# The last two feed-forward parts of a two-layer attention kernel: five banks, activations from the banks, second products part by part

## The chip, the cores and the metric

The kernel runs on one core of a Trainium2 chip. The metric is the device time of one execution in microseconds, the median of several; lower is better. The core has a matrix engine (TensorE, PE in the rows; its weight loads are PEld), a vector engine (VectorE, DVE), an activation engine (ScalarE, ACT), GpSimd (POOL) and SyncE (SP), each of which runs its own list of instructions in order and waits on semaphores. PSUM has eight banks of 512 float32 columns for 128 partitions; matrix products land there and DVE or ACT takes them out.

## The reference

The input is x, four sequences of 512 rows by 128, and a context of 154 rows by 96 for each. Two transformer layers follow each other. Each has attention of the sequence to itself, attention to the context and a feed-forward part, all with a normalisation before and the residual added after:

```
x = attn(norm(x), norm(x)) + x          # phase 0 of layer 0, phase 3 of layer 1
x = attn(norm(x), context) + x          # phase 1, phase 4
layer 0: x = gelu(norm(x) @ w1 + b1) @ w2 + b2 + x             # phase 2
layer 1: a, gate = split(norm(x) @ Wp + bp)                    # phase 5
         x = (a * gelu(gate)) @ Wf + bf + x
```

Layer 0 has 16 heads of 8, layer 1 has 16 heads of 64. The feed-forward part has 512 hidden columns. In the second layer it is gated: 1024 columns are computed, 512 for the gate and 512 for the linear side. All products are float32.

## The kernel before

The work is a list of numbered steps g. At each g every engine does what a planner (`timetable`, L141) put there: the regular work of an attention (scores, maximum, exponentials, normalising, transposes, products with the values) goes at fixed distances, and everything else is a job in a half step, `jobs[2 * g]` or `jobs[2 * g + 1]`. PE does a job in its place in step g; DVE or ACT (function `taker`, L303) takes its result out of the bank, an even job in the same step and an odd one at the start of the next.

An attention of the second layer for one sequence is a run. The order of the runs (`RUNS`, L48) ends with the context attention of sequences 1, 2 and 3: runs 13, 14 and 15. A run of the context attention has four units of four slots, one slot for a step. A slot costs PE the scores (L983), the transposes of the probabilities (L1006, L1010) and a product with the values (L1031, at the end of a unit also L1036); ACT four exponentials (L1130) and two copies (L1148, L1151); DVE the maximum (L1386), the sum (L1401), the reciprocal (L1403) and two scalings (L1406, L1409). Scores lie in the four banks `ps_a`, transposed probabilities in the two banks `ps_b`, the attention's output in `ps_o`; all jobs of this part of the program share the one bank `ps_g`. With one bank each product waits until the product before it has been taken out (`BEFORE`, L329).

At the end of a run its output is copied (L1448), transposed (job `y`, L877) and added to x (L1281). Then the sequence is normalised: statistics (L1340), variance (L1346, L1349), a power on POOL (L713), the scaling (L1358), transposes (job `ln`, L740) and ACT's eviction to `h_t` (L1183). The feed-forward part of a sequence (`mlp`, L247) is then: four gate products of 512 columns (`gate`, L894), each taken by DVE, which adds the bias and writes `hidden` (L1240); one Gelu of ACT over all 2048 columns of `hidden` in place (L1228); four linear products (`lin`, L894), each taken by DVE, which adds the bias and multiplies by the part of `hidden` (L1246); two second products (`out`, L801), each for half of the rows over all four parts, behind a wait for the last `lin`, each added to x by DVE (L1271). SP then stores the sequence (L667). A float32 product is two passes on PE, so one product of 512 columns shows as two matmuls, one of the two `out` as sixteen.

In the planner's result the last slot is in step 411. Before that step's end stand the gate and lin products of sequence 1 (steps 396 to 405), its two `out` (406, 407), the `y` of sequence 2 (the second half of step 408), its normalisation on DVE in steps 409 to 411 and its `ln` job at 412. Its gates are at 414 and 415, the Gelu at 416, lins at 417 and 418, outs at 419, all in `ps_g`, between the value products of run 15, the last of which is in step 418. The `y` of sequence 3 is at 420 behind them, its normalisation in 421 to 423, its `ln` at 424, gates at 426 and 427 in four banks (`ps_g` and three of `ps_a`), Gelu 428, lins 429 and 430, outs 431.

## Time and profile before

| | us |
|---|---|
| median of 3 runs | 1209.2 (1207.89 to 1211.21) |
| the profiled execution | 1210.8 |
| its span in the trace | 1209.0 |
| PE busy in the span | 1130.8 (94%) |
| DVE busy | 846.4 (70%) |
| ACT busy | 782.9 (65%) |
| mean granted clock of TensorE | 0.984 of full |

The span is from the first instruction to the last landing; the profiled execution's own time is 1.8 us above it. Shares are means over very unlike stages: what the end of the program waits for is read from the end alone.

### The profile page before, as it was taken

The page shows a single profiled execution, that of the slowest core. Times are in us where ns is not written, and L with a number is a line of the kernel's source. Part 1 is how long each engine was busy: PE and PEld are TensorE (multiplying, and loading weights), DVE is VectorE, ACT ScalarE, POOL GpSimd, SP SyncE. Part 2 cuts the span into 40 slices and gives each one's busy share as a digit, 9 for nine tenths or more (in the row PEclk, how much of TensorE's full clock was granted, in tenths as well). Part 3 has the DMA queues.
Part 4 walks back from the last instruction along what each step waited for, and adds up shares of the span by engine and source line. Part 5 has one row for each costly group of instructions (what it writes and reads, how often), then busy time and mean ns, then how long its engine had stood idle before and what let it go on. Part 6 is the DMA issues. An engine that isn't in the chain of part 4 may idle for free.

```text
span 1209.0 us, 20007 instructions
## 1 busy us (share of the span) xinstructions
PE 1130.8 (94%) x7168; PEld 580.8 (48%) x7168; DVE 846.4 (70%) x1828; ACT 782.9 (65%) x1772; POOL 105.0 (9%) x171
## 2 busy tenths in 40 slices
PE   4799999999898898999999999989999999998976
PEld 2334343445454444555544654445455456554533
DVE  4888889856573586666776786756757686886753
ACT  3277767777657576677577666766757775775530
POOL 6110111111122010000000000000000000000000
PEclk9999999999999999999999999999999999998998
DMA  3312231213300000000000000000000000000000
GB/s 100 98 42 53 59 81 37 81 29 85 85 19 2 1 1 1 2 1 1 1 1 1 2 1 1 1 1 10 1 1 1 1 1 2 1 1 1 10 0 18
DMA packets 17481, 25.10 MB, mean 21 GB/s; under 512 B 5352, under 2 KB 9448, under 8 KB 17000
## 3 DMA queue, kind: packets, MB, share of 16 engines
q1 hardware_dynamic: 15912, 22.00, 7.0%
q0 software_dynamic: 1472, 1.82, 0.5%
q8 instruction: 59, 0.97, 0.3%
q14 instruction: 38, 0.31, 0.1%
HBM read 7.72 MB, written 1.05 MB: 7 GB/s over the span
## 4 chain that ended last, share of the span: by engine, by line
PE 81%; DVE 8%; ACT 6%; issue 2%; POOL 1%; DMA 1%; SPq 0%; ACTq 0%; DVEq 0%; POOLq 0%
PE ps_a L983 14%; PE ps_o L1027 10%; PE ps_g L768 9%; PE ps_o L959 7%; PE ps_b L997 6%; PE ps_a L938 4%; PE ps_b L915 4%; PE ps_o L1031 4%; PE ps_g L778 3%; PE ps_g L801 3%; PE ps_g L894 3%; PE ps_g L872 3%; PE ps_b L1006 2%; DVE neg L1375 2%; PE ps_a L915 2%
## 5 line engine op out<-in xcount | busy, mean ns | idle before, releaser
L1386 DVE TENSOR_REDUCE neg_max<-ps_a 128x2 f32<-128x1024 f32 (+1 forms) x192 | 207.3, 1080 | 105.2 <-PE ps_a L983 105.1
L1103 ACT ACTIVATE p_t<-ps_a 128x512 f32<-128x512 f32 (+1 forms) x384 | 207.8, 593 | 93.5 <-PE ps_a L938 91.0
L1148 ACT ACTIVATE p_t<-ps_b 128x512 f32<-128x512 f32 x320 | 177.8, 602 | 89.9 <-PE ps_b L997 41.2
L983 PE MATMUL ps_a<-k,q 64*128 64x512 f32 (+1 forms) x1024 | 198.3, 484 | 2.4 <-ACT p L1127 2.4
L1127 ACT ACTIVATE p<-ps_a,neg_max 128x512 f32<-128x512 f32 x256 | 175.2, 702 | 2.7 <-DVE neg_max L1386 2.3
L997 PE MATMUL ps_b<-ident_r,p_r 128*128 128x128 f32 x1024 | 129.6, 271 | 0.1
L997 PEld LDWEIGHTS ps_b<-ident_r,p_r 128*128 128x128 f32 x1024 | 98.7, 141 | 61.2 <-issue 55.9
L768 PE MATMUL ps_g<-h_t,w 128*128 128x512 f32 x214 | 123.6, 660 | 4.3 <-DVE q_parts L1329 2.8
L983 PEld LDWEIGHTS ps_a<-k,q 64*128 64x128 f32 x1024 | 76.0, 187 | 101.6 <-issue 85.3
L1027 PE MATMUL ps_o<-p_t,v 128*64 128x512 f32 x512 | 124.4, 607 | 0.0
L1397 DVE TENSOR_SCALAR p<-p,r_sum 128x512 f32<-128x512 f32 x256 | 117.5, 501 | 4.5
L1375 DVE TENSOR_REDUCE neg<-ps_b 128x1 f32<-128x512 f32 x171 | 112.3, 684 | 10.1 <-PE ps_b L915 9.3
L915 PE MATMUL ps_b<-k,q 64*128 64x512 f32 (+1 forms) x341 | 104.4, 426 | 4.3 <-DVE neg L1375 2.3
L938 PE MATMUL ps_a<-q,k 64*128 64x512 f32 x384 | 101.5, 432 | 1.6 <-DMA q<-few_rows 0.9
L713 POOL TENSOR_TENSOR rstd<-var_eps,minus_half 128x4 f32<-128x4 f32 x24 | 25.0, 1043 | 803.2 <-DVE var_eps L1349 803.2
L1130 ACT ACTIVATE p<-ps_a,neg_max 128x154 f32<-128x154 f32 x256 | 79.0, 402 | 23.5 <-DVE neg_max L1386 23.3
L959 PE MATMUL ps_o<-p_t,v_own 128*32 128x256 f32 x1024 | 83.9, 400 | 1.8 <-issue 1.0
L915 PEld LDWEIGHTS ps_b<-k,q 64*128 64x128 f32 x341 | 48.2, 193 | 60.6 <-issue 41.8
L1166 ACT ACTIVATE q<-ps_g 128x512 f32<-128x512 f32 x64 | 38.7, 605 | 56.8 <-PE ps_g L768 56.6
L1173 ACT ACTIVATE v<-ps_g 128x512 f32<-128x512 f32 x48 | 28.7, 598 | 65.8 <-PE ps_g L778 62.8
L915 PE MATMUL ps_a<-k,q 64*128 64x512 f32 (+1 forms) x171 | 65.3, 422 | 1.7 <-DVE neg L1375 1.7
L1031 PE MATMUL ps_o<-p_t,v 128*128 128x512 f32 x128 | 66.6, 601 | 0.0
(154 smaller groups left out, 1500.3 us busy)
## 6 DMA issues: line engine op xcount, KB each, us to landing
q<-q_parts SPq DMA_DIRECT2D x128, 64.0 KB, 2.1
k<-k_parts SPq DMA_DIRECT2D x64, 64.0 KB, 2.0
w<-wimg_dram SPq DMA_DIRECT2D x2, 1024.0 KB, 5.1
k<-k_parts SPq DMA_DIRECT2D x64, 19.2 KB, 1.8
w<-wimg_dram SPq DMA_DIRECT2D x1, 1088.0 KB, 5.3
xs<-x_dram POOLq DMA_DIRECT2D x4, 256.0 KB, 4.2
out_dram<-xs SPq DMA_DIRECT2D x4, 256.0 KB, 2.2
w<-wimg_dram SPq DMA_DIRECT2D x1, 960.0 KB, 5.1
```

Of the source, the lines that this page charges most:

```text
L768: return pe.matmul(bank[:, 0:nk], W(f"w{kind}{a}", col, col + 128, rows), src[:, 0:nk], start=True, stop=True)
L915: last = pe.matmul(bank_max(n)[:, nk * v:nk * v + nk], q0[r % 2][64 * e:64 * e + 64, 2 * g4 + pp, 128 * t:128 * t + 128], k0[r % 2][64 * e ...
L938: pe.matmul(ps_a[:, bank_exp(r, n), :], k0[r % 2][64 * e:64 * e + 64, 2 * g4 + pp, 128 * kt:128 * kt + 128], q0[r % 2][64 * e:64 * e + 64, ...
L959: last = pe.matmul(ps_o[32 * j:32 * j + 32, cols], v0[a][:, q % 2, kt, col:col + 32], p_t[:, n % NPT, j, cols], start=gi == 0 and kt == 0 ...
L983: last = pe.matmul(ps_a[:, 2 * (n % 2) + e, nk * pp:nk * pp + nk], q1[64 * e:64 * e + 64, par, pp, 128 * i:128 * i + 128], k1[64 * e:64 * ...
L997: last = pe.transpose(ps_b[:, e, 128 * kt:128 * kt + 128].bitcast(F32R), p_r[:, n % NP, e, 128 * kt:128 * kt + 128], ident_r[:])
L1027: last = pe.matmul(ps_o[row:row + 64, :], v1[:, at % NV, kt, row:row + 64], p_t[:, 2 * par + e, kt, :], start=kt == 0, stop=kt == QT - 1)
L1103: act.activation(p_t[0:kn, m % NPT, 2 * pp + e, :], ps_a[0:kn, bank_exp(r, n), :], ACT.Exp).then_inc(exp0_done[e], 1)
L1127: last = act.activation(part, bank, ACT.Exp, bias=minus_max, scale=1.0, accum_out=row_sum[:, n % NR, e, 0:1])
L1148: act.activation(p_t[:, 2 * par + half, :, cols], ps_b[:, half, :].rearrange("k (n q) -> k n q", n=4), ACT.Copy).then_inc(pt_copied, 1)
L1375: dve.tensor_reduce(neg0[:, m % 2, u, e, pp:pp + 1], bank_max(n), AX.X, ALU.max, negate=True).then_inc(max0_done[e], 1)
L1386: dve.tensor_reduce(neg_max[:, n % NR, :, 0:np_], ps_a[:, banks, 0:np_ * nk].rearrange("q e (p k) -> q e p k", p=np_), AX.X, ALU.max, nega ...
```

## The change

The last two feed-forward parts, of sequences 2 and 3 (`LATE`), are no longer placed by the planner's `mlp` but by a list of jobs from step 412 on. Their gate products lie in `ps_g` or the fourth bank of `ps_a` and in the first three banks of `ps_a`, their lin products in the four banks of `ps_a`. ACT takes each gate product itself, as a Gelu with the bias of 512 columns from the bank to `hidden`; DVE takes each lin product once its own gate is there. The second product is one job over all 512 rows: part m of `hidden` is used as soon as `lin` m is taken, and DVE adds it to x in one instruction. Products in `ps_a` wait until all exponentials are done. Besides, all `y` jobs but the last are placed before any normalisation or feed-forward part of the second layer.

The places that follow by the planner's arithmetic: nothing differs before step 404. The `y` of sequence 2 goes to 404 (from 408), and sequence 1's last two lins to 405 and 406 (from 404 and 405), its outs to 407 and 408 (from 406 and 407); the normalisation of sequence 2 is in steps 405 to 407, its `ln` at 409. The list gives for sequence 2: gate 0 at 412, gates 1 and 2 at 413, gate 3 at 414; `y` of sequence 3 and then lin 0 at 419, lins 1 and 2 at 421, `ln` of sequence 3 and then lin 3 at 422, the second product at 423; then for sequence 3 gates at 423 to 425, lins to 427, the second product at 427.

```diff
--- before.py
+++ after.py
@@ -48,6 +48,7 @@
 RUNS = [(a, q) for a in range(2) for q in range(NQ)] + [(2, 0), (2, 1), (3, 0), (2, 2), (2, 3), (3, 1), (3, 2), (3, 3)]
 PHASE_OF = [0, 1, 3, 4]
 FIRST_1 = 2 * NQ
+LATE = [(5, q) for _, q in RUNS[-2:]]
 
 
 
@@ -274,16 +275,33 @@
         for q in range(NQ):
             joins[1, q] = ends[q]
             ready[2, q] = norm(3, q, mlp(2, q, norm(2, q, ends[q])))
-        for r in range(FIRST_1, len(RUNS)):
-            a, q = RUNS[r]
-            n = PHASE_OF[a]
+        for r in range(FIRST_1, len(RUNS) - 1):
             at = start[r] + QT * (units(r) + 1) + LAG_C + 1
             for t in range(QT if is_own(r) else 1):
                 at = place(at, ("y", r, t))
-            joins[n, q] = at + 1
-            ready[a + 1, q] = norm(n + 1, q, at + 1)
-            if a == 3:
+            joins[PHASE_OF[RUNS[r][0]], RUNS[r][1]] = at + 1
+        for r in range(FIRST_1, len(RUNS) - 1):
+            a, q = RUNS[r]
+            ready[a + 1, q] = norm(PHASE_OF[a] + 1, q, joins[PHASE_OF[a], q])
+            if a == 3 and (5, q) not in LATE:
                 mlp(5, q, ready[a + 1, q])
+
+        (_, q1), (_, q2) = LATE
+        assert ready[4, q1] <= end
+        x = 2 * end
+        for more, job in ((0, ("gate", 5, q1, 0)), (2, ("gate", 5, q1, 1)), (1, ("gate", 5, q1, 2)), (1, ("gate", 5, q1, 3)),
+                          (10, ("y", len(RUNS) - 1, 0)), (1, ("lin", 5, q1, 0)), (3, ("lin", 5, q1, 1)), (1, ("lin", 5, q1, 2)),
+                          (1, ("ln", 5, q2)), (1, ("lin", 5, q1, 3)), (1, ("out", 5, q1, 1)),
+                          *((1, (kind, 5, q2, m)) for kind in ("gate", "lin") for m in range(4)), (1, ("out", 5, q2, 1))):
+            x += more
+            while x in jobs:
+                x += 1
+            jobs[x] = job
+            if job[0] == "y":
+                joins[4, q2] = x // 2 + 1
+                norms[5, q2] = x // 2
+            if job[0] == "out":
+                joins[5, job[2]] = x // 2 + 1
         late = [r for r in range(FIRST_1, len(RUNS)) if ready[RUNS[r]] > first_q[r]]
         last = max(list(joins.values()) + [x // 2 for x in jobs]) + 3
         return (late[0] if late else None), start, joins, norms, sorted(jobs.items()), gelus, last
@@ -304,12 +322,17 @@
 
     if job[0] in ("ln", "mt", "back"):
         return "act"
+    if job[0] == "gate" and job[1:3] in LATE:
+        return "act"
     return "act" if job[0] == "fold" or job[0] in "qv" and job[1] >= FIRST_1 else "dve"
 
 
 BANK = {job: 0 for _, job in JOBS}
-for _m in range(4):
-    BANK["gate", 5, NQ - 1, _m] = BANK["lin", 5, NQ - 1, _m] = _m
+for _key in LATE:
+    for _m in range(4):
+
+        BANK["lin", *_key, _m] = _m or 4
+        BANK["gate", *_key, _m] = _m or (0 if _key == LATE[0] else 4)
 
 
 
@@ -804,6 +827,12 @@
             def mlp_result(bank, n, q, half):
 
                 a = PHASES[n][1]
+                if (n, q) in LATE:
+                    for m in range(4):
+                        wait_taken(pe, ("lin", n, q, m))
+                        for t in range(QT):
+                            last = result(bank, hidden[:, m, :], W(f"w2_{a}", 128 * m, 128 * m + 128), t, m == 0, m == 3)
+                    return last
                 if half == 0:
 
                     if a == 0:
@@ -825,7 +854,7 @@
 
                     for e in range(2):
                         pe.wait_ge(exp0_done[e], first_step0(NQ))
-                if kind == "gate" and job[1] == 5 and BANK[job]:
+                if BANK[job] and job[1] == 5 and kind in ("gate", "lin"):
 
                     pe.wait_ge(exp_ready, first_slot(len(RUNS)))
                 if kind == "ln":
@@ -1172,6 +1201,13 @@
                         act.wait_ge(o_filled, at - NV + 1)
                     act.activation(v1[:, at % NV], bank[:].rearrange("k (t n) -> k t n", t=4),
                                    ACT.Copy).then_inc(taken["act"], 1)
+                elif kind == "gate":
+                    n, q, m = job[1:]
+
+                    before = ("out", *LATE[0], 1) if (n, q) == LATE[1] else ("out", 5, RUNS[-3][1], 1)
+                    wait_filled(act, before)
+                    act.activation(hidden[:, m, :], bank_of(job), ACT.Gelu, bias=W("b1_1", 4 + m, 5 + m),
+                                   scale=1.0).then_inc(taken["act"], 1)
                 elif kind == "fold":
                     e, half = job[1:]
 
@@ -1241,8 +1277,11 @@
                                              ALU.add).then_inc(taken["dve"], 1)
                 if kind == "lin":
                     n, q, m = job[1:]
-
-                    dve.wait_ge(gelu_done, GELU_INDEX[n, q])
+                    if (n, q) in LATE:
+                        wait_taken(dve, ("gate", n, q, m))
+                    else:
+
+                        dve.wait_ge(gelu_done, GELU_INDEX[n, q])
                     return dve.scalar_tensor_tensor(out=hidden[:, m, :], in0=bank, scalar=W("b1_1", m, m + 1),
                                                     in1=hidden[:, m, :], op0=ALU.add,
                                                     op1=ALU.mult).then_inc(taken["dve"], 1)
@@ -1264,9 +1303,12 @@
                     return last.then_inc(taken["dve"], 1)
                 if kind == "out":
                     n, q, half = job[1:]
-                    if half == 0:
+                    if half == 0 or (n, q) in LATE:
 
                         dve.wait_ge(bias_added, NORM_INDEX[n, q])
+                    if (n, q) in LATE:
+                        return dve.tensor_tensor(xs[:, q], bank[:].rearrange("q (t n) -> q t n", t=QT), xs[:, q],
+                                                 ALU.add).then_inc(taken["dve"], 1)
                     part = xs[:, q, 2 * half:2 * half + 2, :]
                     return dve.tensor_tensor(part, bank[:, 0:256].rearrange("q (t n) -> q t n", t=2), part,
                                              ALU.add).then_inc(taken["dve"], 1)
```

## Rows read from the trace of the kernel before

**Rows 1.** The page: busy time of each engine, share of the span, instructions.

```profile
PE 1130.8 (94%) x7168; PEld 580.8 (48%) x7168; DVE 846.4 (70%) x1828; ACT 782.9 (65%) x1772; POOL 105.0 (9%) x171
```

**Rows 2.** Windows: stretch, length, busy PE, PEld, DVE, ACT, POOL, granted clock, DMA share, GB/s.

```profile
1119.00:1143.04 24.04, 23.86 (x165) 14.42 (x163) 16.84 (x34) 13.29 (x37) 0.00 (x0) 1.00 0.04 12
1143.04:1155.84 12.80, 9.60 (x60) 5.35 (x59) 12.39 (x34) 7.96 (x25) 2.29 (x2) 1.00 0.01 2
1155.84:1181.10 25.26, 20.51 (x75) 10.09 (x75) 9.24 (x15) 4.72 (x6) 0.00 (x0) 1.00 0.00 0
1181.10:1187.90 6.80, 1.23 (x8) 0.93 (x8) 3.23 (x14) 0.78 (x1) 2.28 (x2) 0.86 0.13 39
1187.90:1206.40 18.50, 15.21 (x48) 9.21 (x48) 6.58 (x10) 1.91 (x1) 0.00 (x0) 0.77 0.00 1
1206.40:1209.00 2.60, 0.00 (x0) 0.00 (x0) 0.00 (x0) 0.00 (x0) 0.00 (x0) 1.00 0.34 101
1200.00:1202.00 2.00, 2.00 (x10) 2.00 (x11) 0.00 (x0) 0.00 (x0) 0.00 (x0) 0.50 0.00 0
```

**Rows 3.** Chain of waits, steps 409 to 415: start, time on the chain, what.

```profile
1146.36 0.78 DVE stats L1340 x4
1147.14 0.71 DVE row_sum L1401
...
1148.95 0.71 DVE neg_max L1386
1149.66 0.30 DVE mv L1346 x4
...
1152.67 1.02 DVE xn L1358 x4
...
1158.27 0.93 PE ps_g L894 x2
1159.20 0.86 PE ps_o L1031 x2
```

**Rows 4.** Timeline of steps 413 and 414: start, length, engine, instruction, [idle before <- releaser].

```profile
1155.84 0.54 PE L1006 MATMUL ps_b<-ident_r,p_r 128*128 128x128 f32 x4 [0.55 <-DVE p L1409]
...
1162.62 1.12 PE L894 MATMUL ps_g<-h_t,w 128*128 128x512 f32 x2 [0.84 <-DVE hidden L1240]
```

**Rows 5.** Timeline, the last feed-forward part and what leads to it.

```profile
1174.20 0.69 DVE L1448 COPY y_t<-ps_o 128x512 f32<-128x512 f32 x1 [0.96 <-PE ps_o L1036]
...
1181.07 0.54 PE L877 MATMUL ps_g<-ident_r,y_t_r 128*128 128x128 f32 x4 [0.52 <-DVE xs L1271]
...
1187.01 0.78 ACT L1183 ACTIVATE h_t<-ps_g,w 128x512 f32<-128x512 f32 x1 [18.57 <-PE ps_g L740]
...
1187.94 2.05 PE L894 MATMUL ps_g<-h_t,w 128*128 128x512 f32 x2 [0.96 <-ACT h_t L1183]
...
1189.78 4.27 PE L894 MATMUL ps_a<-h_t,w 128*128 128x512 f32 x6
...
1194.74 2.74 PE L894 MATMUL ps_a<-h_t,w 128*128 128x512 f32 x6
...
1199.75 3.61 PE L801 MATMUL ps_g<-w,hidden 128*128 128x128 f32 x16 [2.28 <-DVE hidden L1246]
...
1203.88 2.05 PE L801 MATMUL ps_g<-w,hidden 128*128 128x128 f32 x16 [0.52 <-DVE xs L1271]
```

**Rows 6.** The page's groups: line, engine, form, count, busy us, mean ns, idle before.

```profile
L1148 ACT ACTIVATE p_t<-ps_b 128x512 f32<-128x512 f32 x320 | 177.8, 602 | 89.9 <-PE ps_b L997 41.2
...
L1127 ACT ACTIVATE p<-ps_a,neg_max 128x512 f32<-128x512 f32 x256 | 175.2, 702 | 2.7 <-DVE neg_max L1386 2.3
```

**Rows 7.** Timeline of ACT at the Gelu of sequence 1.

```profile
1101.70 1.28 ACT L1228 ACT_TABLE_LOAD   x1
1102.99 1.91 ACT L1228 ACTIVATE hidden<-hidden 128x2048 f32<-128x2048 f32 x1
```

**Rows 8.** The instructions of line 1228: duration ns min/median/max, first and last start.

```profile
L1228 ACT ACT_TABLE_LOAD  x7: 1283/1283/1283, 325.2 to 1159.0; - x7
```

## The prediction

> **What bounds the kernel now.** I read the page first: PE is busy 94% of the span [rows 1], which tells what bounds most of the program, and nothing of its end. The change touches nothing before step 404, so I went to the windows of the end, cut where the chain of waits changes hands [rows 2]. The reader is to see four stages. Up to 1143.04 (the scores of step 409) PE is full, 23.86 of 24.04, and DVE has room, 16.84. From there to 1155.84 DVE is full, 12.39 of 12.80, and PE is at 9.60. From 1155.84 to 1181.10 no engine is full. After 1181.10 each engine waits for the next: 25.3 us for one normalisation and one feed-forward part, and 2.60 more for the last store.
>
> The chain of waits then says why DVE bounds the second stage: a slot costs it 2.5 us (from 1147.14 to the end of the maximum at 1149.66), and the normalisation of sequence 2 stands between the slots: 0.78, 0.30 and 1.02, with 0.2 for the short instruction behind the variance, 2.3 us in all [rows 3]. The timeline says why the third stage is loose. A product of 512 columns (1.12) waits 0.84 for DVE to empty the one bank [rows 4], so eight such products and two second products cost a bank's round each, and the Gelu over all four parts, 1.91 [rows 7], lies between the gates and the lins.
>
> **The change part by part.** All times are of the profiled execution.
>
> Order of steps 404 to 408: the `y` of sequence 2 comes first, two lins and two outs of sequence 1 one place later. PE does the same work up to 1143.04, and PE is what is full there, so I cost this at 0. What covers it is DVE's room of 7.2 us, into which 2.3 us of normalisation now come. If each of them held PE, it would cost 2.3; below zero it can't go by more than the 0.2 us that PE idles. POOL's power and bias for that sequence come with it, 14 us sooner, and POOL is empty. SP's queue has only stores in it: that of sequence 1 moves a step later, that of sequence 2 some 4 us sooner, and both land under other work.
>
> Steps 409 to 413: without the normalisation DVE is 2.3 us shorter. PE gets the first gate (0.93 [rows 3]) earlier than before: 9.60 + 0.93 = 10.5, and the stretch is now 12.8 - 2.3 = 10.5. The two are level, so I take 2.1 of the 2.3; the bounds are 0 and 2.3. The transposes of slot 410 then start at 1155.84 - 2.1 = 1153.7.
>
> From there to the last value product of run 15 PE has, in its own order: two sets of transposes (0.55 each), three gates (0.93 to 0.95) and eight value products (0.86 each [rows 3]), 1.1 + 2.8 + 6.9 = 10.8. Each gate has its own bank, so none waits for a bank. They do wait for the last exponential, which comes behind the last maximum and before slot 410's transposes. A new thing stands in ACT's queue: the table load (1.28 [rows 7]) and a Gelu stand ahead of the copies of slot 410, and two Gelus ahead of those of slot 411. A Gelu of 512 columns from a bank isn't in the trace; the exponential with a bias takes 0.70 and the copy 0.60 [rows 6], so these bound it from both sides; I take 0.70, since it has the bias. ACT is then free of the copies of slot 410 at 1153.7 + 1.3 + 0.7 + 0.9 = 1156.5, and PE comes to slot 411's transposes, which need them, at 1153.7 + 0.55 + 0.95 + 0.86 + 0.95 = 1157.0: no stall, by 0.5. Value products end at 1164.5; before they ended 9.7 us later, at 1174.2.
>
> The Trainium skill speaks against this point. At 1101.70 the load took 1.28 us and the Gelu behind it started at 1102.99, 0.01 later [rows 7]. The page "ScalarE: Activation LUTs", section "What ACT_TABLE_LOAD costs", adds a drain to every switch, 2.66 us in all. By that the copies of slot 410 come at 1157.9 and the end 0.9 later; by the row the end stays. I go by the row.
>
> Normalisation of sequence 3: the copy of the output (0.69) starts at once instead of behind sequence 2's outs. The `y` transposes start at 1164.5 + 0.8 = 1165.3. Before, 5.94 us lay from them (1181.07) to ACT's `h_t` (1187.01) [rows 5]; DVE now takes lin 0 (0.8, by the 0.84 that a product waited for a take [rows 4]) in the middle, while lin 1 falls into POOL's power. So `h_t` starts at 1165.3 + 6.7 = 1172.0 and is done at 1172.8. The wait that this adds: lin 3 of sequence 2 stands behind these transposes on PE, and so does its whole second product, since `ps_g` must be free. Lin 3 (0.9) is done by then.
>
> Second product of sequence 2: 32 passes of 128 columns, 2 x 2.05 = 4.1 [rows 5], to 1176.95. Sequence 3's gates stand behind it on PE, though `h_t` was there at 1172.8: that is 4.1 us on the path that sets the end, and its DVE addition is off it. Then eight products without a bank to wait for: six passes took 2.74, about 0.43 a pass, so 16 x 0.43 = 6.9, to 1183.85. The Gelus run beside them, gate by gate, the last ready by 1181.5, and the lin takes trail by one. The second product starts with the parts that are ready: 4.1, to 1187.95. DVE's addition of 512 columns, 0.7, to 1188.7; from there to the end of the span 2.60 as before: 1191.3.
>
> The clock: granted 0.50 (1.2 GHz) at 1200 to 1202, behind an idle time of 2.28 us of PE [rows 2, 5]. In the new order PE idles from the end of lin 2 at 1168.7 to the `ln` transposes at 1171.2, 2.5 us. I take it that the clock falls here too. Rows for the price: the fall at 1187 cost (2.05 - 1.12) + (4.27 - 2.74) = 2.5 us, that at 1199.75 cost 3.61 - 2.05 = 1.6 [rows 4, 5]. I take the mean, 2.1; the bounds are 0 and 2.5. Span 1193.4, 15.6 less than before. The other side of the sum: idle time of PE beyond the 2.5 falls away, so the two falls of before (4.1 us together) become one.
>
> To the measured time: 1210.8 is 1.8 above the span and 1.6 above the median of 1209.2. So 1193.4 + 1.8 - 1.6 = 1193.6.
>
> **Rivals.** (a) No fall of the clock: 1191.3 + 0.2 = 1191.5. For it: PE does lins up to 1168.7, and idle times of 0.84 left it at 1.00. Against: the fall after 2.28.
>
> (b) Table loads between Gelu and Copy. ACT now alternates between them. If Copy needed the table of Exp, four more loads of 1.28 would stand in its queue: slot 411's copies would come at 1162.6, and the five value products behind them would end at 1166.9 instead of 1164.5. That is 2.4 more, 1196.0. In the trace the last load of a Gelu is at 1159.0 and there are 7 for 8 Gelus [rows 8]: the Identity of `h_t` at 1187.01 [rows 5] took no table away. Copy behind a Gelu is not shown. The same page, section "Table sets: the hidden batching unit", has copy and identity in every set; by that rule there is one load.
>
> (c) The early normalisation holds PE: steps 404 to 408 cost 2.3, or the 2.1 of steps 409 to 413 don't come: 1195.7 to 1195.9, both 1198. For it: the order of DVE in steps 405 to 407, where a take stands behind each of its parts. Against: 7.2 us of room.
>
> (d) Slower than before: the clock stays at 1.2 GHz from the second stage's end. PE's work on the path is 10.8 + 0.5 + 0.5 + 4.1 + 6.9 + 4.1 = 26.9 us; at half the clock it costs 26.9 more, 1218. It decides from 17.7 us of path work at the low clock, that is if it falls before 1163 and never comes back. For it: value products and gates in other banks are work that the trace had at 1.00 only in looser order. Against: 1.00 throughout 1155.84 to 1181.10 with PE at 20.51 of 25.26, and each fall ended while PE was full [rows 2, 5].
>
> (e) It doesn't do what it says, as the `y` of sequence 3 or a bank holds the gates back: the third stage stays, and only the Gelu of sequence 3 (1.9) and its second product (1.6 by a fall less) gain: 1209.2 - 3.5 = 1205.7.
>
> **How the numbers follow.** Forecast with its clock fall 0.55; (a) 0.17; (b) 0.06; (c) 0.13; (d) 0.03; (e) 0.06. The range takes in (a) less 2 us for bank and issue gaps that I rounded up, 1189.5, and (c) in full, 1198.5. A measurement tells 0.3%, 3.6 us, from no change. (e) lies at that bound and I give half of it to each side; (d) is slower, the others are faster by far more: faster 0.94, within 0.03, slower 0.03.
>
> **What would show it.** The scores of step 409 at 1143 in both; the transposes of slot 410 at 1153.7; one load and four Gelus of 0.70 by 1160; the last output copy (L1448 by its old number) at 1164.5; `h_t` of sequence 3 at 1172; a granted clock of 0.50 in some microseconds after 1171; the second product's 32 passes once at mixed clock and once in 4.1; the span at 1193.4. Wrong if the scores of step 409 are late by over 1 us, if ACT shows more than one load behind step 412, or if PE idles between the gates and the values.

## The result and the profile after

| | before | after |
|---|---|---|
| median of 4 executions, same session | 1210.2 (1207.89 to 1211.76) | 1190.47 (1186.39 to 1191.67) |
| ratio to before | | 0.9825 (0.9800 to 0.9849) |
| profiled execution, its span | 1210.8, 1209.0 | 1189.7, 1187.8 |
| mean granted clock in it | 0.984 | 0.989 |
| from the scores of step 404 to the end of the span | 88.2 | 69.9 |

The change gains 19.7 us by the medians; 0.9825 of the 1209.2 that the forecast started from is 1188.0, a gain of 21.2. I had forecast 15.6 (1193.6, range 1189.5 to 1198.5). The direction and the place are right, the size is not: the median, 1190.5, is just inside the range, but the kernel before ran at 1210.2 beside it, slower than the 1209.2 that I started from, so the gain is larger, and by the ratio the time lies under the range.

The page of the changed kernel, busy time of each engine, against [rows 1]:

```profile
span 1187.8 us, 20011 instructions
...
PE 1122.9 (95%) x7168; PEld 578.0 (49%) x7168; DVE 839.2 (71%) x1818; ACT 785.1 (66%) x1778; POOL 105.2 (9%) x171
```

PE is busy 7.9 us less, though the products are the same. 2.3 of it lie ahead of step 404, where only the clock differs. The 5.6 behind it are in part time at the higher clock; in part the products stand closer, so that the end of one lies under the start of the next: a product of 512 columns shows 1.12 alone and takes 0.86 from start to start in a row.

The windows of its end, from the second row on cut at the same events as [rows 2] (scores of step 409, transposes of slot 410, `y` transposes of sequence 3, its `h_t`, its gates, the last addition's end); columns as there:

```profile
1118.70:1140.14 21.44, 21.27 (x123) 12.95 (x122) 17.62 (x44) 12.37 (x34) 2.29 (x2) 1.00 0.00 1
1140.14:1150.31 10.17, 10.17 (x62) 5.82 (x61) 9.79 (x21) 7.33 (x22) 0.00 (x0) 1.00 0.10 27
1150.31:1161.73 11.42, 10.54 (x34) 4.91 (x33) 2.19 (x5) 5.07 (x9) 0.00 (x0) 1.00 0.00 0
1161.73:1167.95 6.22, 3.69 (x15) 1.94 (x16) 5.10 (x17) 0.00 (x0) 1.63 (x2) 1.00 0.00 1
1167.95:1173.90 5.95, 5.95 (x35) 5.11 (x35) 0.75 (x1) 0.78 (x1) 0.66 (x1) 0.71 0.01 3
1173.90:1185.20 11.30, 10.60 (x50) 6.58 (x48) 4.36 (x6) 2.75 (x4) 0.00 (x0) 1.00 0.08 23
1185.20:1187.80 2.60, 0.00 (x0) 0.00 (x0) 0.03 (x1) 0.00 (x0) 0.00 (x0) 1.00 0.34 101
1169.00:1171.00 2.00, 2.00 (x10) 1.93 (x10) 0.75 (x1) 0.00 (x0) 0.00 (x0) 0.50 0.04 8
```

The DVE-bound stretch of 12.80 us is 10.17, with PE now full in it. From slot 410's transposes to the `y` of sequence 3 it was 25.2 us with PE at 20.5; now 11.4 with 10.5. The feed-forward part of sequence 3 has PE at 10.60 of 11.30. Only the normalisation (6.22) is loose, and behind it the granted clock is 0.50 for a while, as the last row shows.

The timeline there (start, length, engine, instruction, idle before and its releaser), against [rows 4, 5, 7]:

```profile
1150.18 1.28 ACT L1209 ACT_TABLE_LOAD   x1
...
1151.48 0.69 ACT L1209 ACTIVATE hidden<-ps_g,w 128x512 f32<-128x512 f32 x1
...
1152.06 0.59 ACT L1177 ACTIVATE p_t<-ps_b 128x512 f32<-128x512 f32 x1
...
1160.89 0.69 DVE L1490 COPY y_t<-ps_o 128x512 f32<-128x512 f32 x1 [9.01 <-PE ps_o L1065]
...
1161.73 0.51 PE L906 MATMUL ps_g<-ident_r,y_t_r 128*128 128x128 f32 x4 [0.88 <-DVE y_t L1490]
...
1167.40 0.51 PE L763 MATMUL ps_g<-ident_r,xn_r 128*128 128x128 f32 x4 [2.53 <-DVE xn L1400]
...
1167.75 1.59 PE L923 MATMUL ps_a<-h_t,w 128*128 128x512 f32 x2
1167.95 0.78 ACT L1219 ACTIVATE h_t<-ps_g,w 128x512 f32<-128x512 f32 x1 [12.39 <-PE ps_g L763]
...
1169.14 4.92 PE L824 MATMUL ps_g<-w,hidden 128*128 128x128 f32 x32
...
1173.90 7.03 PE L923 MATMUL ps_a<-h_t,w 128*128 128x512 f32 x16
...
1180.77 3.73 PE L824 MATMUL ps_g<-w,hidden 128*128 128x128 f32 x32
...
1184.54 0.69 DVE L1310 TENSOR_TENSOR xs<-ps_g,xs 128x512 f32<-128x512 f32 x1 [2.82 <-PE ps_g L824]
```

There is one table load and a Copy (1152.06) stands between two Gelus without another. The Gelu started at 1151.48, 0.02 behind the load. Value products end at 1160.85, 42.9 us behind step 404, where they ended 53.3 behind it. The two passes of lin 3 (1167.75) took 1.59 and the second product 4.92 at mixed clock; the second product of sequence 3, at full clock, took 3.73.

**The first surprise: 2.9 us ahead of the change.** Step 404 starts at 1117.94 here (1120.82 before), though both kernels have the same instructions up to it. I laid the two traces side by side, instruction by instruction. The distance between them is flat and jumps at few places, and each jump, but for one of 0.3 us at 186, is a stretch at 1.2 GHz that only one of the two has or that is longer in one. Windows of the kernel before, then of the changed one; the column that counts is the granted clock, the third from the end:

```profile
127.00:132.00 5.00, 4.20 (x28) 1.72 (x28) 3.14 (x7) 2.62 (x5) 1.86 (x2) 0.66 0.68 226
229.00:237.00 8.00, 6.32 (x58) 2.79 (x54) 7.51 (x16) 5.54 (x11) 2.64 (x3) 1.00 0.51 160
410.00:415.00 5.00, 4.74 (x21) 3.26 (x22) 1.38 (x4) 1.54 (x5) 0.00 (x0) 0.66 0.00 0
796.00:801.00 5.00, 3.90 (x11) 1.61 (x12) 2.27 (x4) 3.42 (x11) 0.00 (x0) 0.66 0.00 0
```

```profile
127.00:132.00 5.00, 4.34 (x44) 2.08 (x48) 4.51 (x10) 3.62 (x8) 1.87 (x2) 1.00 0.77 239
229.00:237.00 8.00, 7.19 (x48) 2.83 (x48) 4.86 (x10) 3.89 (x8) 1.87 (x2) 0.57 0.45 143
410.00:415.00 5.00, 3.35 (x24) 2.47 (x24) 1.22 (x4) 2.94 (x9) 0.00 (x0) 1.00 0.00 0
796.00:801.00 5.00, 4.17 (x18) 2.02 (x20) 2.46 (x5) 4.95 (x12) 0.00 (x0) 1.00 0.00 0
```

At 127, 410 and 796 the kernel before had a low stretch and the changed one had none; at 229 it was the other way round. These jumps are 1.4, 1.6 and 1.5 us for the changed kernel and 1.6 against it; one of 1.1 against it at 330 and one of 1.0 for it at 1107 are of the same kind, where one trace has the longer low stretch.

### The profile page after: what moved, and what is told of

Its sections match the earlier page's. It is cut to its first block, busy times and chain, and to the rows that moved or that the text cites. A ratio compares the mean times of both kernels' runs of the same rounds, so it can differ in the third digit from the quotient of the medians.

```text
span 1187.8 us, 20011 instructions
## 1 busy us (share of the span) xinstructions
PE 1122.9 (95%) x7168; PEld 578.0 (49%) x7168; DVE 839.2 (71%) x1818; ACT 785.1 (66%) x1778; POOL 105.2 (9%) x171
## 4 chain that ended last, share of the span: by engine, by line
PE 83%; DVE 7%; ACT 6%; issue 2%; POOL 1%; DMA 1%; SPq 0%; ACTq 0%; DVEq 0%; POOLq 0%
PE ps_a L1012 14%; PE ps_o L1056 10%; PE ps_g L791 9%; PE ps_o L988 8%; PE ps_b L1026 6%; PE ps_a L967 4%; PE ps_o L1060 4%; PE ps_b L944 4%; PE ps_g L801 3%; PE ps_g L824 3%; PE ps_g L901 3%; PE ps_b L1035 2%; PE ps_g L923 2%; PE ps_a L944 2%; DVE neg L1417 2%
```

## The experiments

Each run gives a profile, whose start up to step 404 is the same program in all of them, and executions. "Behind step 404" is the time from the scores of that step (the matmul right behind the 32 small ones that fill `v_tail`) to the end of the span. The last columns are the mean of all executions of that kernel over all sessions and their number.

| kernel | step 404 starts | behind it | executions, mean | number |
|---|---|---|---|---|
| before | 1120.8, 1122.2 | 88.2, 88.2 | 1210.6 | 88 |
| changed | 1117.9, 1118.0, 1123.5 | 69.9, 68.5, 68.5 | 1190.2 | 13 |
| order_only | 1124.2 | 82.1 | 1206.3 | 12 |
| whole_gelu | 1121.2 | 69.0 | 1191.4 | 5 |
| one_bank | 1120.4 | 93.8 | 1213.9 | 10 |
| one_bank_fill | 1120.6 | 85.4 | 1207.1 | 12 |
| parts_wait | 1122.1 | 72.2 | 1195.6 | 6 |
| fill_gap | 1121.1 | 68.4 | 1191.4 | 6 |
| fill_before | 1124.5 | 86.5 | 1206.9 | 12 |
| second_hidden | 1118.8, 1124.3 | 65.9, 65.9 | 1189.4 | 11 |

The part behind step 404 repeats to 0.1 us wherever the clock does the same; the part ahead of it scatters by 6.5 us. The standard error of a mean is 0.3 for the kernel before and 0.3 to 0.9 for the others. The kernel before alone had means of 1209.5 to 1212.2 in different sessions, so a difference of 1 or 2 us between two rows of the table says little. Where two kernels ran in one session, or each has its ratio to the kernel before of its session, that is the better comparison, and it is given below.

### Chance or something of the change ahead of step 404: after_again, before_again, after_third

No edit.

> The changed kernel once more, to split the gain into what the end of the program brings and what lies ahead of step 404, where both kernels do the same. Theory 1 (chance): in the profiled pair the changed kernel was already 2.9 us ahead at step 404, in five jumps up and down, each of which falls together with a stretch of low granted clock in one of the two kernels; such stretches come at other places in each execution. Then in a new profile the scores of step 404 start anywhere between 1117 and 1123 us after the start, later by about 0.4 us for each us of low clock ahead of it, the part from there to the end takes 69.9 us as before give or take 1, and the mean of the executions is 18 to 20 us under the kernel before. Theory 2 (the change brings the start something as well, by where its code or its transfers lie): step 404 starts at 1117.9 give or take 0.5 again, whatever the low clock ahead of it.

> The kernel before once more. Ten profiles so far have the same instructions up to step 404 and come to it between 1117.9 and 1124.5 us; low-clock time ahead of it was 24 to 41 us. The kernel before has one such profile, 1120.8, and each run of the changed kernel 1117.9 and 1118.0. Chance: here it lies anywhere from 1118 to 1124, by 1109 + 0.39 us for each us of low clock, and so does the next profile of the changed kernel. Something systematic: the kernel before comes to 1120.8 give or take 1 and the changed kernel to 1118.0 give or take 0.5. The part behind step 404: 88 us, less what of the two falls in it (4.1 us) happens not to come.

> The changed kernel a third time, beside the version with the second hidden tile on the same chip. Chance: step 404 anywhere from 1118 to 1124. Something systematic: at 1118.0 give or take 0.5. The part behind step 404: 68.5 us without a fall of the clock, 69.9 with it. The executions' median: 1189 to 1191.

Measured: the changed kernel started step 404 at 1118.0 again, which looked like something systematic, and then at 1123.5; the kernel before at 1122.2. So it is not systematic. Ratios to before: 0.9823 (0.9801 to 0.9844) for after_again, 0.9838 (0.9813 to 0.9863) for after_third, 1.000 (0.998 to 1.002) for before_again. Over the fourteen profiles the start of step 404 goes with the time at 1.2 GHz ahead of it (24 to 41 us): 0.36 us later for each us, correlation 0.87. That is a correlation, and the jumps above, each at a stretch of low clock, say which way it runs. The 84 executions of the kernel before whose clock was recorded agree for the whole: 0.88 us longer for each 0.001 of mean clock, correlation 0.88, and 0.001 is 2.4 us at 1.2 GHz. In both later profiles of the changed kernel the fall behind the normalisation was absent; this is the window of after_third:

```profile
1155.00:1192.00 37.00, 30.23 (x131) 17.26 (x129) 13.30 (x31) 9.43 (x17) 2.29 (x2) 1.00 0.05 15
```

The granted clock is 1.00 throughout and the part is 68.5 instead of 69.9. PE's idle time ahead of the `ln` transposes was 2.5 us in all three.

### The order alone: order_only

```diff
-        for r in range(FIRST_1, len(RUNS)):
-            ... (y jobs, then norm, then mlp, run by run)
+        for group in (range(FIRST_1, len(RUNS) - 1), range(len(RUNS) - 1, len(RUNS))):
+            for r in group:
+                ... (all y jobs)
+            for r in group:
+                ... (norm, and mlp for a == 3)
```

> The kernel before with one part of the change: the outputs of the second layer's attentions are placed before any normalisation or feed-forward part, so that sequence 2 is normalised in steps 405 to 407. Banks, the one Gelu and the split second products are as before. My theory: DVE's full stretch of steps 409 to 411 loses 2.3 us, and the feed-forward part of sequence 2, a chain of one bank, starts some 2 us sooner for that again: 2 to 5 us faster, about 1206. The rival (the early normalisation only moves the work into a stretch that PE fills): within 0.5 us of the kernel before.

Ratio 0.9960 (0.9945 to 0.9975): 4.8 us faster than the kernel before in the executions of the session, 6.0 behind step 404. The `y` of sequence 3 stands here:

```profile
1180.91 0.51 PE L878 MATMUL ps_g<-ident_r,y_t_r 128*128 128x128 f32 x4 [0.88 <-DVE y_t L1449]
```

That is 56.7 us behind step 404, where it was 60.3: 3.5 us are the earlier normalisation and the feed-forward part that starts sooner. The other 2.5 are the clock:

```profile
1189.59 3.37 PE L895 MATMUL ps_a<-h_t,w 128*128 128x512 f32 x6
...
1198.66 2.02 PE L802 MATMUL ps_g<-w,hidden 128*128 128x128 f32 x16 [2.27 <-DVE hidden L1247]
```

The idle time of 2.27 us ahead of the last second products was followed by no fall here, so the first of them took 2.02 where it took 3.61. The other fall came as before, but lay more under PE's idle time, so six gate passes took 3.37 where they took 4.27. The rival falls.

### Activations from the banks: whole_gelu

```diff
...
-    if job[0] == "gate" and job[1:3] in LATE:
-        return "act"
...
-                    if (n, q) in LATE:
-                        wait_taken(dve, ("gate", n, q, m))
-                    else:
-                        dve.wait_ge(gelu_done, GELU_INDEX[n, q])
+                    dve.wait_ge(gelu_done, GELU_INDEX[n, q])
```

> The changed kernel without activations from the banks: DVE takes each gate product and adds the bias, and ACT applies one Gelu to all 2048 columns in place, as before; the five banks and the second products part by part stay. Theory A (the activations from the banks carry part of the gain): the one Gelu of 1.91 us and the bias of the last gate come into the chain of the last sequence, 2 to 3 us slower than the changed kernel. Theory B (they were hidden by the lin products, which PE needs 3.4 us for in any case): the last gate product is out of its bank at 1178.1, the Gelu done at 1180.1, DVE's four lin takes at 1183.1, and the last part of the second product ends at 1184.1 to 1184.6, where it ended at 1184.5: within 0.5 us of the changed kernel.

Behind step 404 69.0 against 68.5 of the changed kernel at the same full clock: 0.5 us. Ratio to before 0.9836 (0.9815 to 0.9857). Theory B holds by the profiles: the activations from the banks are worth half a microsecond there. The executions of the same session lie 1.8 us apart with a standard error of 1.2, which can't decide between 0.5 and theory A's 2 to 3. The Gelu was in the long chain before, but in the new order the lin products, which PE has to do anyway, lie beside it. In this run's profile PE idles only 0.30 us ahead of the last second product.

### Five banks: one_bank and one_bank_fill

```diff
-        BANK["lin", *_key, _m] = _m or 4
-        BANK["gate", *_key, _m] = _m or (0 if _key == LATE[0] else 4)
+        BANK["lin", *_key, _m] = BANK["gate", *_key, _m] = 0
```

> The changed kernel with all products of the last two feed-forward parts in one bank; order, activations from the bank and second products part by part stay. My theory: each product now waits until the one before it is taken, 1.12 + 0.75 + 0.1 us for each of the eight of sequence 3 in place of 0.86, 8 to 9 us, and 3 to 4 more for sequence 2's, whose lin 3 and second product stand behind each other's takes: 11 to 13 us slower than the changed kernel, 1201 to 1203. The rival (the takes were the bound all along, so that banks bring little by themselves): under 4 us slower.

Ratio 1.0023 (1.0006 to 1.0040): slower than the kernel before, and 25.3 us behind the changed kernel where I had 11 to 13. The windows show what I had left out:

```profile
1170.00:1184.00 14.00, 10.60 (x28) 5.69 (x29) 3.44 (x8) 0.78 (x1) 2.28 (x2) 0.50 0.00 1
1184.00:1200.00 16.00, 10.41 (x30) 4.58 (x29) 2.19 (x3) 2.75 (x4) 0.00 (x0) 0.93 0.05 16
1200.00:1209.00 9.00, 7.31 (x24) 5.11 (x24) 1.50 (x2) 0.00 (x0) 0.00 (x0) 0.50 0.00 0
```

```profile
1180.11 6.59 PE L823 MATMUL ps_g<-w,hidden 128*128 128x128 f32 x32 [0.84 <-DVE hidden L1284]
...
1193.19 1.12 PE L922 MATMUL ps_g<-h_t,w 128*128 128x512 f32 x2 [0.78 <-ACT hidden L1208]
...
1201.47 2.08 PE L922 MATMUL ps_g<-h_t,w 128*128 128x512 f32 x2 [0.84 <-DVE hidden L1284]
```

PE works 1.12 us and waits 0.78 to 0.87 for the take, or works 2.08 where the clock is low. The granted clock is 0.50 from 1169 to 1186 and again from 1200 to 1210. In between, from 1187.5, six products and their waits ran at full clock, behind a second product of 6.59 us without a wait: the clock doesn't fall at once with this rhythm. So the second run filled the waits with products whose result nobody reads:

```diff
                 last.then_inc(gen_filled, 1)
+                if kind == "lin" and job[1:3] == LATE[0] or kind in ("gate", "lin") and job[1:3] == LATE[1]:
+                    pe.matmul(ps_b[:, 0, :], W("w1_1", 0, 128), h_t[:, LATE[0][1], :], start=True, stop=True)
```

> The one-bank version, with one product of 512 columns whose result nobody reads behind each lin of sequence 2 and each gate and lin of sequence 3, where PE waits 0.78 to 0.84 us for the take. It splits what one bank costs behind step 404 (93.75 against 68.46 of the changed kernel without a fall, 25.3 us, with 28.2 us of low clock in it) into waits and clock. My theory: the waits alone are 11 to 13 us, the rest is the clock, which fell because PE worked in short pieces with as long pauses; filled, the clock stays at 1.00 and the part behind step 404 takes 80 to 82 us, 1203 for a whole execution. The rival (the waits are the whole cost and the low clock only goes with them): 92 to 94 us again. A filler takes 0.86 us and holds the bank's next product up by up to 0.1, 1 us over all twelve.

```profile
1175.00:1206.00 31.00, 25.98 (x105) 13.79 (x104) 5.38 (x8) 3.53 (x5) 0.65 (x1) 1.00 0.06 17
```

The clock falls at 1169 as it did without the fillers, but is back after 3.4 us instead of 17 and stays up, and 85.4 us lie behind step 404: in this pair of profiles 8.4 of the 25.3 us were the clock and 16.9 the waits, some of it still that one stretch. The executions show less, 5.1 us between the two by their ratios (1.0023 and 0.9981) and 6.7 by their means. My 80 to 82 was too low for the waits; the rival, that the waits are the whole, falls. The Trainium skill's page "TensorE: Matmul & The Clock Gate", section "A second HAM failure mode: psum-queue depth-cycling", tells of a PE that idles briefly between groups of products often enough for the clock to go down and up again. These two runs agree: with waits of 0.78 to 0.87 us the clock went down twice and came back twice, and with the waits filled it went down once.

Taking all banks away is more than taking the change back, as the kernel before had four banks for sequence 3's products already. The 25 us say what five banks are worth in the new order, not what their share of the 20 us gained is; no run here has the new order with banks for sequence 3 alone.

### Part by part: parts_wait

```diff
-                    for m in range(4):
-                        wait_taken(pe, ("lin", n, q, m))
+                    wait_taken(pe, ("lin", n, q, 3))
+                    for m in range(4):
```

> The changed kernel, but both second products wait for the last lin take before their first part, as the kernel before did. My theory: each starts one lin take later, sequence 2's by 1.0 us (from 1169.14 to 1170.15) and sequence 3's by 0.95, and PE idles that long: 1.5 to 2 us slower than the changed kernel. The rival (the part-wise wait brings more, as it also keeps the clock up): over 3 us slower. The other rival (nothing, as the second product is bound by its weight loads): within 0.5.

```profile
1173.94 5.44 PE L824 MATMUL ps_g<-w,hidden 128*128 128x128 f32 x32 [0.94 <-DVE hidden L1285]
...
1187.19 3.81 PE L824 MATMUL ps_g<-w,hidden 128*128 128x128 f32 x32 [0.94 <-DVE hidden L1285]
```

Two idle times of 0.94 are there as expected, 1.9 us. But the second product of sequence 2 took 5.44 against 3.84 in the run of the changed kernel without a fall, as the clock fell at its start: 72.2 against 68.5, 3.7 us. The executions agree: 4.2 us (standard error 0.9) against fill_gap, below, which ran in the same session and has 68.4 behind step 404, and 4.1 by the ratio, 0.9863 (0.9833 to 0.9894), against a mean of 0.9829 for the changed kernel. The 5.4 of the table's means mixes sessions. So over 3 us were lost, as the rival said, where the waits themselves are 1.9. That the added wait brought the fall is likely but not shown: one profile has it, and one of the changed kernel's three had a fall without that wait.

### The idle times: fill_gap and fill_before

```diff
                 if kind == "ln":
+                    if job == ("ln", *LATE[1]):
+                        for _ in range(2):
+                            pe.matmul(ps_b[:, 0, :], W("w1_1", 0, 128), h_t[:, LATE[0][1], :], start=True, stop=True)
```

> The changed kernel with two more products of 512 columns, whose result nobody reads, put into a free bank between lin 2 of sequence 2 and the transposes of sequence 3's normalised rows, where PE idles for 2.53 us. It tells the price of the clock's fall there: behind that idle time the granted clock was at 0.50 from 1168.2 to 1171.6, lin 3 took 1.59 us and the second product 4.92 where the same product took 3.73 later. Theory 1 (the idle time brings the fall): the clock stays at 1.00 from step 404 to the end in all profiles and the part behind step 404 is 1.5 us shorter, 68.4. Theory 2 (the fall comes in any case, by what the engine did in the microseconds before): it stays, and the part behind step 404 takes 69.9.

```profile
1121.00:1186.00 65.00, 63.23 (x326) 37.31 (x321) 39.77 (x92) 28.92 (x72) 4.58 (x4) 1.00 0.03 9
```

Full clock and 68.4 us, 1.5 less than the first profile of the changed kernel; but two plain profiles of it had no fall either. The price of a fall there is confirmed. That the filler prevents the fall is not: one profile can't show it, and the executions (ratio 0.9829, 0.9800 to 0.9859) gained nothing.

```diff
             def product(job):
                 kind, bank = job[0], bank_of(job)
+                if job in (("ln", 5, NQ - 1), ("out", 5, NQ - 1, 0)):
+                    for _ in range(5 if kind == "ln" else 2):
+                        pe.matmul(ps_b[:, 0, :], W("w1_1", 0, 128), h_t[:, NQ - 2, :], start=True, stop=True)
```

> The kernel before with products whose result nobody reads in the two idle times of PE in the last feed-forward part: five of 512 columns ahead of the transposes of sequence 3's normalised rows, two ahead of its second product. It tells how much of the kernel before's end was the clock. My theory: both falls (1186 and 1199.7) go and with them 4.1 us (2.5 and 1.6), 1206 for 1210. The rival (idle time is not what brings the falls): the same time as the kernel before. If the fillers take longer than the idle time, up to 0.5 us of the gain goes.

```profile
1158.00:1163.00 5.00, 4.45 (x15) 2.34 (x15) 3.09 (x8) 1.99 (x6) 0.68 (x1) 0.66 0.00 0
1175.00:1181.00 6.00, 5.16 (x9) 2.03 (x8) 2.07 (x3) 0.00 (x0) 0.00 (x0) 0.72 0.00 0
1181.00:1208.00 27.00, 22.63 (x103) 13.72 (x102) 11.15 (x28) 2.69 (x2) 2.29 (x2) 1.00 0.04 10
```

From the `y` transposes to the end it is 23.7 us, where the kernel before took 27.9: the two falls cost 4.2, as its rows said. Two others came earlier in this profile, at 1159 and 1176, in the stretch with one bank, so that 86.5 us lie behind step 404. Ratio 0.9956 (0.9936 to 0.9977), 5.3 us under the kernel before of the session where I had 4.1. That the fillers, and not chance, kept the clock up is supported by this and by the falls of the kernel before, which came in both of its profiles.

### A version that PE doesn't wait in: second_hidden, second_again

```diff
+        def hidden_of(n, q):
+            return p_t[:, 0] if (n, q) == LATE[1] else hidden
...
+BANK["out", *LATE[0], 1] = 5          # the first of the two banks ps_b
...
-                          (1, ("ln", 5, q2)), (1, ("lin", 5, q1, 3)), (1, ("out", 5, q1, 1)),
+                          (1, ("lin", 5, q1, 3)), (1, ("ln", 5, q2)), (1, ("out", 5, q1, 1)),
...
                 if kind == "ln":
+                    if job == ("ln", *LATE[1]):
+                        mlp_result(bank_of(("out", *LATE[0], 1)), *LATE[0], range(0, 2))
...
```

> A version meant to beat both kernels. It is the changed kernel with three edits: sequence 3's gates and lins are kept in a second hidden tile (in the space of the transposed probabilities, which are done with); the second product of sequence 2 has a bank of its own; and its first two parts stand on PE behind lin 3 of sequence 2 and ahead of sequence 3's `ln` transposes, where PE idled. My theory: PE's idle time of 2.53 us is filled, the fall of the clock goes, and only two parts (1.9 us) instead of lin 3 and four parts stand between the transposes and sequence 3's gates, which start at 1170 instead of 1173.9: 3.5 to 4.5 us faster than the changed kernel, 65.5 to 66.5 us behind step 404 instead of 69.9. The rival (DVE, which takes lins, normalises and adds in that stretch, is late with the lin takes, so that the parts wait): 1 to 2 us faster only.

> The version with the second hidden tile a second time, to settle whether its 2.6 us behind step 404 (65.85 against 68.46 of the changed kernel without a fall) show in whole executions, which scatter by 4 to 6 us. If they do, its executions lie 2 to 4 us under those of the changed kernel of the same call, and the two calls together give 1187 to 1189 against 1190; if something else gives them back, the medians agree within 1 us.

```profile
1166.40 1.95 PE L830 MATMUL ps_b<-w,hidden 128*128 128x128 f32 x16
...
1168.13 0.39 PEld L769 LDWEIGHTS ps_g<-ident_r,xn_r 128*128 128x128 f32 x4
...
1168.80 2.05 PE L830 MATMUL ps_b<-w,hidden 128*128 128x128 f32 x16
...
1170.68 7.03 PE L932 MATMUL ps_a<-h_t,w 128*128 128x512 f32 x16
...
1177.55 3.73 PE L830 MATMUL ps_g<-w,p_t 128*128 128x128 f32 x32
```

PE runs from one to the next. Both profiles have 65.9 us behind step 404, 2.6 under the changed kernel at full clock and 4.0 under it with its fall. In the executions it is 1189.4 against 1190.2, with a standard error of 0.6 on each, ratios to before 0.9813 (0.9783 to 0.9842) and 0.9826 (0.9801 to 0.9850). Within one session it was 1.5 us (standard error 1.4; 2.2 by the medians) under the changed kernel, where I had 2 to 4, and 2.0 (1.2) under fill_gap. So the profiles show the gain, and whole executions point the same way without telling it from chance. Their mean clock was lower, 0.9865 against 0.9881, and by the 0.88 us above that hides 1.4 us. Whether a kernel whose end is denser loses clock elsewhere, or this was chance over 11 executions, stays open.

## Why the prediction was wrong in size

By its own steps, in the first profile of the changed kernel, all counted from the scores of step 404:

- **Steps 404 to 408 at no cost.** Right: the scores of step 409 are 22.2 us behind step 404 in both. Rival (c) falls.
- **Steps 409 to 413, 2.1 us.** It was 2.6, outside the bounds of 0 and 2.3 that I gave. Without the normalisation the stretch is PE's and took 10.2, where I had 10.5 plus 0.2: I added a gate's full step to PE's busy time, in which a product that stands alone shows its end as well. And DVE lost 2.6, not 2.3 (9.79 for 12.39): the take of sequence 2's `y` left the stretch too, which I had not counted, and the shorter addition of an `out` of sequence 1 came in. Here they are, the first from the kernel before, the second from the changed one:

```profile
1143.14 0.69 DVE L1281 TENSOR_TENSOR xs<-ps_g,xs 128x512 f32<-128x512 f32 x1 [0.48 <-PE ps_g L877]
```

```profile
1140.25 0.42 DVE L1313 TENSOR_TENSOR xs<-ps_g,xs 128x256 f32<-128x256 f32 x1 [1.99 <-PE ps_g L824]
```

- **10.8 us to the last value product.** 10.5. No stall at the Gelus; each took 0.69, near the 0.70 I took from the exponential. Rival (b) falls: there is one load behind step 412, though the Copy at 1152.06 stands between two Gelus. The Trainium skill's page "ScalarE: Activation LUTs", section "Table sets: the hidden batching unit", has copy in every set, and the trace agrees. The drain that the Trainium skill states on the same page, section "What ACT_TABLE_LOAD costs", doesn't show: the load took 1.28 us, and the Gelu stood 0.02 behind it. Here the measurement decides.
- **Normalisation.** 6.22 from `y` to `h_t`, where I had 6.7. The 5.94 of before had transposes at the low clock in it, and lin 0 hid a little.
- **Second products, 4.1 each.** They took 3.67 in the run without a fall (from 1168.89 to the gates at 1172.56) and 3.77 for the last. This is the term that was plainly mis-sized, 0.8 us together: I doubled 2.05, which is from the first start to the last end. The last end lies 0.17 behind the next start, and that tail hides under the next product.
- **Gates and lins, 6.9.** 6.87, and 3.3 from the end of the last product to the end of the span as forecast.
- **The clock, 2.1.** It fell where I said, but cost 1.4, and it did so in one of three profiles. Rival (a), no fall, to which I gave 0.17 against 0.55, came in the other two.

Together 2.7 us in this profile and 4.1 in the two others: the sum comes to 72.6 behind step 404 and the runs show 69.9, 68.5 and 68.5. The other 2.9 us of the profiled pair lie ahead of step 404 and are chance. Over all executions the gain is 20.4 us (standard error 0.7), and 18.3 to 19.7 of it show behind step 404; the remaining 1 us or so is within the scatter.

The mechanism held; the step that failed is the sum, which came out too long in five terms, all in the same direction: the second products (0.8 us), the DVE-bound stretch (0.5), the normalisation (0.5), the products up to the last value product (0.3) and the price of the clock (0.7, or the whole 2.1 where no fall came). The range took in the clock's 2.1 and 2 us of such rounding, and the two later profiles use up both: with the start of the kernel before they come to 1120.8 + 68.5 + 0.2 = 1189.5, its lower bound (0.2 is from span to median, as in the forecast). What it had nothing for was the scatter of the start, 6.5 us between profiles of the same instructions, though the three executions given for the kernel before already lay 3.3 us apart.

Rival (e) falls, and so does (d) for this kernel. Its mechanism, a clock that stays low over many microseconds, is real all the same: in one_bank it stayed low for 17 us, and without that cost one_bank would have been faster than the kernel before, as one_bank_fill was (85.4 us behind step 404 against 88.2). There it came with short pauses; no run here shows it under full work.

## What to carry to other kernels

When products are chained, take the step from one start to the next off the chain of waits, not the length of a merged row, and count the pipeline's tail once. Before a stage is said to lose one piece of work, list all that leaves it and all that comes in. Banks, the order of steps and waits by parts have no fixed value each: one bank in place of five cost 25 us in this order, and the Gelu over all four parts in place of those from the banks 0.5, since what one edit frees is only worth what no other work hides; and an edit that removes short pauses of PE can be worth its clock as well. Before a forecast of a per cent, find out how far two executions of the same instructions lie apart, and where, and compare only what ran in one session.

## What the runs showed of the hardware

- The same instructions came to step 404 between 1117.9 and 1124.5 us in fourteen profiles, by where TensorE was granted 1.2 GHz.
- PE's idle time of 4.65 us ahead of the `ln` transposes had a fall of the clock in it in all three profiles that have it (both of the kernel before, and order_only). One of 2.3 to 2.5 us was followed by a fall in some and by none in others: 2.28 was in the kernel before, 2.27 was not in order_only, 2.5 was once in four profiles (the three of the changed kernel and whole_gelu).
- In one_bank the clock stayed at 0.50 for 17 us while PE worked up to 2.1 us and waited 0.8 in turns and then did most of a second product of 6.59 us, and work of 1.1 us with the same waits ran at 1.00 for 12 us before it fell. The third stage of the kernel before, with such waits and value products between, kept 1.00 in both of its profiles and fell twice in that of fill_before.
- Products of 128 columns, each with its weight load, run at 0.115 us a pass back to back (3.67 for 32); the merged row of 16 shows 2.05, with the end of the last pass in it [rows 5].
